# Feed-forward in four passes of 512 tokens, the first of them split over its weight blocks, in place of five passes

## What was changed

There are four passes of 512 tokens. The first takes 66 slots: blocks 0 to 21 on the first 256 tokens, blocks 22 to 43 on all 512, and blocks 0 to 21 again on the other 256. The state-space work is in five groups of 2, 2, 4, 4 and 4 token tiles; the second group lies in the first 22 slots of the first pass, the third in its slots 20 to 50, the fourth and the fifth beside passes two and three. Only the second group keeps TensorE's transposes. The weight rings have 7 places each, some of them lying over the hidden buffer or the buffers of the state-space part: 5 in the first 22 slots, then 3 for gate and 2 for up, in the last 22 slots of the first pass 5 and 4, in later passes 3 and 2. A weight block is asked for when the block ahead of it in its place is used up. In the last pass the last column group runs tiles 0 and 1 together, then 2, then 3.

```diff
-PASS = (256, 512, 512, 512, 256)
-NP = len(PASS)
-NO = tuple(n // 128 for n in PASS)
-OT = tuple(sum(NO[:i]) for i in range(NP))
+NP = 4
+PT = 4
+NTOK = 128 * PT
 BLK = 256
-RING = tuple(4 if n == 256 else 2 for n in PASS)
-
-FRONT = ((0, 1, 2, 3), (0, 1, 2, 3, 5, 6, 9, 10),
-         (0, 1, 3, 4, 6, 7, 10, 11), (0, 1, 3, 4, 6, 7, 10, 11),
-         (0, 1, 3, 4))
-BUS = ((5, 7), (5, 7, 10, 14), (6, 9, 12, 16), (6, 9, 12, 16), (6, 9))
-BACK = ((11, 15), (11, 15, 19, 23), (12, 16, 20, 24), (12, 16, 20, 24),
-        (12, 16))
-LASTSLOT = (24, 32, 34, 34, 26)
+
+GN = (2, 2, 4, 4, 4)
+NG = len(GN)
+GO = tuple(sum(GN[:i]) for i in range(NG))
+BESIDE = (None, 0, 0, 1, 2)
+LEAD = GN[0]
+
+ENTER = 22
+NS = (HB + ENTER, HB, HB, HB)
+S0 = tuple(sum(NS[:i]) for i in range(NP))
+
+FRONT = (None, (0, 1, 2, 3), (20, 21, 23, 24, 26, 27, 30, 31),
+         (5, 6, 8, 9, 11, 12, 15, 16), (5, 6, 8, 9, 11, 12, 15, 16))
+BUS = (None, (5, 7), (26, 29, 32, 35), (11, 14, 17, 21), (11, 14, 17, 21))
+BACK = (None, (11, 13), (33, 36, 39, 42), (18, 21, 25, 29),
+        (18, 21, 25, 29))
 
 QD = 2
-OFF = (0, 5, 5, 6)
-
-
-
-
-WD0_ISSUE = ((25, 29, 33, 37), (30, 33, 37, 40), (30, 33, 37, 40),
-             (31, 34, 37, 40), ())
-WD0_CONV = ((30, 34, 38, 42), (34, 37, 41, 44), (34, 37, 41, 44),
-            (35, 38, 41, 44), ())
-DGS = ((0, 1, 2, 3),) * 4 + ((3, 0, 1, 2),)
+
+
+WD0_ISSUE = ((44, 47, 51, 55), (30, 33, 37, 40), (30, 33, 37, 40), ())
+WD0_CONV = ((50, 54, 58, 62), (34, 37, 41, 44), (34, 37, 41, 44), ())
+DGS = ((0, 1, 2, 3),) * 3 + ((3, 0, 1, 2),)
 
 L4_ROOT = 1
-L4_APPLY = ((2, 3, 5, 6),) * 4 + ((2, 4, 11, 13),)
+L4_APPLY = (2, 3, 5, 6)
+
+WG_AT = (185, 193, 165, 173, 90, 60, 68)
+WU_AT = (189, 197, 169, 177, 181, 64, 72)
+
+
+def slot(p, i):
+
+    if p:
+        return i, 0, NTOK
+    if i < ENTER:
+        return i, 0, 256
+    if i < HB:
+        return i, 0, NTOK
+    return i - HB, 256, NTOK
+
+
+def hb_done(p, hb):
+
+    return S0[p] + hb + 1 + (HB if p == 0 and hb < ENTER else 0)
+
+
+def places():
+
+    gate, up = [], []
+    for n in range(S0[-1] + NS[-1]):
+        if n < ENTER:
+            gate.append(n % 5)
+            up.append(n % 5)
+        elif n < ENTER + 2:
+            gate.append(2 + n - ENTER)
+            up.append(2 + n - ENTER)
+        elif n < HB:
+            gate.append((4, 0, 1)[(n - ENTER - 2) % 3])
+            up.append(n % 2)
+        elif n < NS[0]:
+            gate.append((5, 6, 1, 4, 0)[(n - HB) % 5])
+            up.append((5, 6, 0, 1)[(n - HB) % 4])
+        else:
+            gate.append((1, 4, 0)[(n - NS[0]) % 3])
+            up.append((0, 1)[(n - NS[0]) % 2])
+    return gate, up
...
+    x1last = x1t + [vf32(109, 2048), vf32(117, 2048)]
...
-    wgb = [vbf(185, 2048), vbf(193, 2048), vbf(165, 2048), vbf(173, 2048)]
-    wub = [vbf(189, 2048), vbf(197, 2048), vbf(169, 2048), vbf(177, 2048)]
+    wgb = [vbf(at, 2048) for at in WG_AT]
+    wub = [vbf(at, 2048) for at in WU_AT]
...
-        return 4 if q % 2 == 1 or q == 0 else 0
+        return 0 if q == 3 else 4
...
+        def front_and_back(q):
+            for j in range(8):
+                if j in (4, 5):
+                    u_tile(q, j + 2)
+                transpose_a(q, j)
+                if j in (0, 1):
+                    u_tile(q, j + 4)
+            for k in range(4):
+                x1_store(q, k)
+                transpose_x(q, k)
...
+        q_.wait_ge(xn_ok, LEAD)
+        q_.wait_ge(xn_dve, LEAD)
+        for b in range(2):
+            q_.wait_ge(x1_out[b], 16)
+        for j in range(2, 4):
+            u_tile(1, j)
+        for j in range(2):
+
+            q_.wait_ge(a_app, fi0(1) + j + 1)
+            u_tile(2, j)
+        for k in range(2):
+            x1_store(1, k)
+
+        q_.wait_ge(xn_ok, GO[2])
+        for b in range(2):
+            q_.wait_ge(x1_out[b], 32)
+        for j in range(2, 4):
+            u_tile(2, j)
+        front_and_back(2)
+        q_.wait_ge(x1_ok, 2 * PT)
+        x1_load(0, 0)
+        x1_load(0, 1)
...
+        def gate_weights(n):
+            hb = slot(*in_pass(n))[0]
+            if gate_at[n] >= 5:
+                g.wait_ge(bu_mm, 2 * PT)
+            g.dma_start(wgb[gate_at[n]][:, :],
+                        d_in["wg"][hb, :, :]).then_inc(
+                            wg_in[gate_at[n]], 16)
+
+        def up_weights(n):
+            hb = slot(*in_pass(n))[0]
+            if up_at[n] in (5, 6):
+                g.wait_ge(bu_mm, 2 * PT)
+            g.dma_start(wub[up_at[n]][:, :],
+                        d_in["wu"][hb, :, :]).then_inc(
+                            wu_in[up_at[n]], 16)
+
+        def asked_at(at, n):
+
+            before = slot_before(at, n)
+            if before is None:
+                return n - 5 if n < HB else n - 3
+            return before
...
+            for i in range(NS[p]):
+                n = S0[p] + i
+                for m in range(max(n + 1, 5), total):
+                    if asked_at(gate_at, m) == n:
+                        g.wait_ge(g_mm, n + 1)
+                        gate_weights(m)
+                for m in range(max(n + 1, 5), total):
+                    if asked_at(up_at, m) == n:
+                        g.wait_ge(u_mm, n + 1)
+                        up_weights(m)
...
-            n_tok = PASS[p]
-            if p < QD:
-                wait_evac(t, jobs_through(p) - 1, 0)
-                wait_evac(t, jobs_through(p) - 1, 1)
+            if p == 0:
+                wait_evac(t, tj["x", LEAD - 1], 0)
+                wait_evac(t, tj["x", LEAD - 1], 1)
             else:
-                t.wait_ge(xnt_in, xnt_count(OT[p] + NO[p] - 1))
-            for hb in range(HB):
-                n = p * HB + hb
-                b, use = wuse[p, hb]
-                t.wait_ge(wg_in[b], 16 * use)
-                if hb == 0 and p >= 1:
-                    t.wait_ge(e_st, s2n(p - 1, 2, NO[p - 1] - 1))
+                t.wait_ge(xnt_in, xnt_count(PT * p + PT - 1))
+            for i in range(NS[p]):
+                n = S0[p] + i
+                hb, c0, c1 = slot(p, i)
+                gb, ub = gate_at[n], up_at[n]
+                if p == 0 and i == ENTER:
+                    wait_evac(t, tj["x", PT - 1], 0)
+                    wait_evac(t, tj["x", PT - 1], 1)
+                t.wait_ge(wg_in[gb], 16 * uses_of(gate_at, n))
+                if i == 0 and p >= 1:
+                    t.wait_ge(e_st, s2n(p - 1, 2, PT - 1))
                 if n >= 2:
                     t.wait_ge(h_ok, n - 1)
                 for kt in range(16):
-                    mm = t.matmul(ffn_bank(p, 2 * hb)[:, 0:n_tok],
-                                  wgb[b][:, kt * 128:(kt + 1) * 128],
-                                  xnt[p % 2][:, kt * n_tok:(kt + 1) * n_tok],
+                    mm = t.matmul(ffn_bank(p, 2 * i)[:, 0:c1 - c0],
+                                  wgb[gb][:, kt * 128:(kt + 1) * 128],
+                                  xnt[p % 2][:, kt * NTOK + c0:
+                                             kt * NTOK + c1],
                                   start=(kt == 0), stop=(kt == 15))
                     if kt == 15:
                         mm.then_inc(g_mm, 1)
...
+        for tiles in ((0, 1), (2,), (3,)):
             for hb in range(HB):
                 r, o = hb // 11, hb % 11
-                if o == 0:
+                if o == 0 and tiles[0] == 0:
                     t.wait_ge(wdz, 4 * (wdn(p, 3) - 1) + r + 1)
-                mm = t.matmul(s2_bank_ap(p, 3, ti),
-                              Hbuf[:, hb * PASS[p] + ti * 128:
-                                   hb * PASS[p] + (ti + 1) * 128],
-                              wdp[r][:, o * 512:(o + 1) * 512],
-                              start=(hb == 0), stop=(hb == HB - 1))
-                if hb == HB - 1:
-                    mm.then_inc(s2_done, 1)
```

More of the change, by code:

```diff
@@ L239, in build_program @@
     res_out = [sem(f"res_out{i}") for i in range(2)]
-    wg_in = [sem(f"wg_in{i}") for i in range(4)]
-    wu_in = [sem(f"wu_in{i}") for i in range(4)]
+    x1_tail = [sem(f"x1_tail{i}") for i in range(2)]
+    tail_out = [sem(f"tail_out{i}") for i in range(PT)]
+    wg_in = [sem(f"wg_in{i}") for i in range(7)]
+    wu_in = [sem(f"wu_in{i}") for i in range(7)]
     wd_in = [sem(f"wd_in{i}") for i in range(4)]
@@ L293, in tile_buf, with home, col_tile @@
         return row_tile(j) if own_tile(j) else 2 + j % 2
+    def home(q):
+        return (0, 0, 1, 2, 3)[q]
+    def col_tile(q, k):
+        return GO[q] + k - PT * home(q)
     uuse = {}
     ucnt = [0, 0, 0, 0]
-    for q in range(NP):
-        for j in range(2 * NO[q]):
+    for q in range(NG):
+        for j in range(2 * GN[q]):
             ucnt[tile_buf(j)] += 1
             uuse[fi0(q) + j] = (tile_buf(j), ucnt[tile_buf(j)])
[L302 to L310, removed]
+    tj = {("a", 0): 0, ("a", 1): 1, ("a", 2): 2, ("a", 3): 3, ("x", 0): 4,
+          ("x", 1): 5}
+    for s in range(NS[0]):
+        for j in range(2 * GN[1]):
```

(245 more changed lines are left out.)

187 lines of the change are left out of this document (90 added, 97 removed).

## The program it belongs to

```python
# x = u, (4, 4096, 2048) float32
x = x + layernorm(ssm(layernorm(x)))      # layer norms without weights, eps 1e-5
x = x + layernorm(ffn(layernorm(x)))

def ssm(u):     # 32 complex states, scanned along the 4096 tokens
    Bu = einsum('bld,nd->bln', u, B_bar)
    _, xs = associative_scan(op, (a, Bu), axis=1)
    return 2 * real(einsum('bln,dn->bld', xs, C_tilde)) + D * u

def ffn(x):     # 8-bit weights, HID = 5632, DIM = 2048
    gate = silu(((wq_gate - 128) * s_gate) . x)
    up   = ((wq_up - 128) * s_up) . x
    return ((wq_down - 128) * s_down) . (gate * up)
```

## The kernel as it stood

| | |
|---|---|
| time, median of 3 runs | 1989.45 us (1989.13 to 1990.62) |
| span of the profiled execution, slowest core | 1991.0 us |
| spans of the 8 cores in it | 1969.7 to 1991.0 us |
| TensorE busy (PE) | 1914.7 us, 96% |
| VectorE, ScalarE, GpSimd busy | 35%, 15%, 22% |
| moved by DMA | 444.37 MB, mean 223 GB/s |
| chain that ended last | PE 88%, DMA 6%, DVE 3%, issue 2% |

### Profiler output for the unedited kernel

The page is one execution under the profiler, slowest core; times in us unless marked ns, Lnnn a source line. Parts: engine busy times, 40 slices in busy tenths (PEclk is TensorE's granted clock), DMA queues, the critical chain, the costliest instruction groups (busy, mean ns, idle before and its releaser), DMA issues.

```text
span 1991.0 us, 27772 instructions; the slowest of 8 cores (1969.7 to 1991.0 us)
## 1 busy us (share of the span) xinstructions
PE 1914.7 (96%) x10544; PEld 1026.9 (52%) x10544; DVE 696.0 (35%) x1034; ACT 305.0 (15%) x361; POOL 430.3 (22%) x716
## 2 busy tenths in 40 slices
PE   3899999999999999999999999999999999999997
PEld 2788744444444444444444444444444444488853
DVE  6667232444441222344453122332241122232124
ACT  4534100221110000222111000022010000021101
POOL 6345210231321100123222100023121110033300
PEclk9899999999999999999999999999999999999999
DMA  9789986885677432798569544286467544299955
GB/s 282 260 274 349 360 303 218 243 225 181 183 262 246 159 145 88 263 257 209 167 213 293 193 157 163 80 323 189 139 207 258 197 159 145 88 334 411 304 200 200
DMA packets 150368, 444.37 MB, mean 223 GB/s; under 512 B 72672, under 2 KB 72672, under 8 KB 130400
## 3 DMA queue, kind: packets, MB, share of 16 engines
q0 software_dynamic: 74736, 341.87, 50.4%
q1 hardware_dynamic: 75504, 100.73, 17.4%
HBM read 224.71 MB, written 33.55 MB: 130 GB/s over the span
## 4 chain that ended last, share of the span: by engine, by line
PE 88%; DMA 6%; DVE 3%; issue 2%; ACT 1%; POOL 0%; DVEq 0%; ACTq 0%; POOLq 0%; SPq 0%
PE ps L1194 30%; PE ps L1152 28%; PE ps L1164 28%; DMA arena<-wg 3%; DMA arena<-wu 2%; PE ps L1029 1%; DVE arena L1296 1%; PE ps L1064 1%; PE ps L1211 1%; DMA arena<-u 0%; DVE arena L1370 0%; PE ps L976 0%; DMA arena<-wd 0%; DVE arena L1450 0%; DVE arena L1463 0%
## 5 line engine op out<-in xcount | busy, mean ns | idle before, releaser
L1152 PE MATMUL ps<-arena 128*128 128x512 bf16 (+1 forms) x3520 | 651.5, 339 | 13.6 <-DMA arena<-wg 12.3
L1164 PE MATMUL ps<-arena 128*128 128x512 bf16 (+1 forms) x3520 | 649.5, 338 | 7.0 <-DMA arena<-wu 6.7
L1194 PE MATMUL ps<-arena 128*128 128x512 bf16 x2728 | 589.6, 379 | 0.0
L1152 PEld LDWEIGHTS ps<-arena 128*128 128x128 bf16 x3520 | 345.7, 98 | 284.7 <-issue 22.2
L1164 PEld LDWEIGHTS ps<-arena 128*128 128x128 bf16 x3520 | 344.4, 98 | 275.6 <-issue 14.5
L1194 PEld LDWEIGHTS ps<-arena 128*128 128x128 bf16 x2728 | 267.0, 98 | 321.4
L1502 DVE SCALAR_TENSOR_TENSOR arena<-ps,arena 128x512 bf16<-128x512 f32 (+1 forms) x220 | 141.5, 643 | 731.9 <-PE ps L1164 730.2
L947 ACT ACTIVATE arena<-ps,arena 128x512 bf16<-128x512 f32 (+1 forms) x220 | 132.3, 601 | 1510.9 <-PE ps L1152 1510.7
L645 POOL DMA_DIRECT2D arena<-wg x220 | 124.4, 565 | 600.4 <-PE ps L1152 508.2
L1511 DVE TENSOR_SCALAR arena<-arena 128x5632 bf16<-128x5632 bf16 x76 | 123.8, 1629 | 316.9 <-DMA arena<-wd 316.8
L650 POOL DMA_DIRECT2D arena<-wu x220 | 124.3, 565 | 473.4 <-PE ps L1164 468.5
(11 more groups left out here) (135 smaller groups left out, 491.7 us busy)
## 6 DMA issues: line engine op xcount, KB each, us to landing
arena<-wg POOLq DMA_DIRECT2D x220, 512.0 KB, 5.1
arena<-wu POOLq DMA_DIRECT2D x220, 512.0 KB, 4.8
arena<-wd POOLq DMA_DIRECT2D x76, 1408.0 KB, 6.0
arena<-uprev SPq DMA_DIRECT2D x16, 1024.0 KB, 9.5
arena<-u SPq DMA_DIRECT2D x16, 1024.0 KB, 12.6
x1sp<-arena SPq DMA_DIRECT2D x16, 1024.0 KB, 5.8
arena<-x1sp SPq DMA_DIRECT2D x16, 1024.0 KB, 9.3
out<-arena SPq DMA_DIRECT2D x14, 1024.0 KB, 6.7
```

Source lines behind the costliest of these rows:

```text
L1152: mm = t.matmul(ffn_bank(p, 2 * hb)[:, 0:n_tok], wgb[b][:, kt * 128:(kt + 1) * 128], xnt[p % 2][:, kt * n_tok:(kt + 1) * n_tok], start=(kt ...
L1164: mm = t.matmul(ffn_bank(p, 2 * hb + 1)[:, 0:n_tok], wub[b][:, kt * 128:(kt + 1) * 128], xnt[p % 2][:, kt * n_tok:(kt + 1) * n_tok], start ...
L1194: mm = t.matmul(s2_bank_ap(p, dg, ti), Hbuf[:, hb * n_tok + ti * 128: hb * n_tok + (ti + 1) * 128], wdp[r][:, o * 512:(o + 1) * 512], star ...
```

## Timing with the edit

Slower: a run takes 1.1% more time than it did.

The changed kernel takes 2012.62 us (median of 4 runs, 2011.18 to 2016.42): it is slower, 1.011 times the kernel before (95% interval 1.0097 to 1.0124). Ratios compare undisturbed runs only.

The account below looks back on a forecast made before the run. TensorE, busy for 96% of the span, was taken to bound the kernel, so time is its work plus idle: 1989 - 7 - 1 - 6 + 5 = 1980 us, rounded, range 1965 to 1992 us.

Parts of the forecast that it names:

- Work: 7 us less for matmuls and transposes: TensorE's work: about 2 us from fewer 256-token block pairs, 5.3 us from tiles moved to DMA transposes; -7 us.
- The last pass no longer waits for its down pieces: Last pass: a quarter of the down projection takes twice as long, so its piece is not waited for; -1 us.
- A third gate place: Second and third pass: about 9 us lost in each to weights and slower clock; a third comes back, -6 us for both.
- 5 us at the new edge, slot 22: First pass, second pair of tiles normalized within 22 slots: VectorE slips and TensorE's wait at slot 22, charged +5 us.
- A loss in the short slots "like before": First pass on 256 tokens: weights at 92% DMA share as before, a like loss of some 5 us, no change in sum.
- a way to the slow side: Norm chain misses slot 22 by some 15 us and the short third stage stalls another 8 us: 1998 us.

## Review

### Why the prediction was wrong

The prediction said 1980 us, range 1965 to 1992, and faster; the kernel got slower by 1.1%. The main cause of the outcome: the change laid DMA transposes over slots of 256 tokens, where weights are wanted fastest, and over the first down weights. One transpose took 34 us there, and TensorE stood for 23.0 us behind it. With just two transposes (the normalized rows of tiles 6 and 7) given to TensorE, the ratio to the kernel before fell from 1.011 to 1.0027.

- **Work: 7 us less for matmuls and transposes. Right.** TensorE's busy time fell from 1914.7 to 1907.6 us. A gate or up product takes 1.75 us on 256 tokens and 3.45 us on 512, before and after.
- **The last pass no longer waits for its down pieces, 1 us. Right.** The 1.3 us wait there is gone.
- **A third gate place gives back 6 us of weight waits. Wrong.** With two places again the ratio was 1.0115 against 1.011, no difference. In passes two to four TensorE waited 13.2 us for gate weights with two places and 13.0 us for up weights with three: the wait went to the stream that still had two. The loss it was taken from was misread as well: 9 us in each of two passes was expected to shrink, but the trace before has 325 - 318.3 = 6.7 us in the second pass and 9.7 us in the third.
- **5 us at the new edge, slot 22. Too much.** The first 512-token product started 0.2 us behind the last of 256; TensorE was busy for 89.8 of the 90 us ahead of it. The close spacing on VectorE cost nothing there.
- **A loss in the short slots "like before", some 5 us, and so no change in the sum. This step failed.** The prediction compared the new third stage, the last 22 slots of the first pass on 256 tokens, with the old first pass by slot length and DMA share (92%). But in the old first pass the group beside the slots was transposed on TensorE, and the last pass had no group beside it. Short slots and DMA transposes had never met. In the third stage they did, with the down pieces: the core moved 291 GB/s during the transpose and 415 GB/s right behind it. With the two transposes taken out the same stretch ran at 406 GB/s, and TensorE waited 5.2 us for weights in it, the size that the prediction had expected. With the transposes left and the down pieces asked for later, the 23 us wait went too (ratio 1.0047): tile 6's transpose, for which ScalarE waits, took 9.4 us. Tile 7's, which no SiLU waits for, still took 28.3 us there, with no down piece asked for in its first 20 us. So either one out ends the long wait, but a slow transpose does not need the down pieces. The prediction had a stall of the third stage, of 8 us, only as a way to the slow side, together with a normalization chain 15 us late at slot 22; that chain was in time.
- **The spacing of the back steps was not priced.** The back steps are the product with C and what follows it. The third group's tiles are two steps, six slots, apart where buffers are shared; before it was eight. GpSimd's skip product (D * u, 4.05 us) is issued five slots behind the earlier step, so VectorE came to it before it was done, and TensorE waited 9.5 us ahead of the product with C, where this wait had been 2.1 us. With the first two back steps a slot earlier the ratio fell to 1.0065, 9 us less.

The order on ScalarE alone is not the cause, though the chain of waits points there. Tile 7's rows were written into the buffer of tile 6, ahead of a SiLU. With a buffer of their own SiLU did not wait, and TensorE waited 18.6 us for weights in the same stage instead; the ratio stayed at 1.0111. A part of that came from GpSimd, which waited 9.4 us for a late store before it could ask for more; how large a part stays open.

The two repairs together, transposes and spacing, gave 0.9954, which is 1980.3 us: what the prediction had summed, although with 2 x 0.89 us of TensorE's transposes added, no gain from the third place and no loss at slot 22. Its terms for the last two, -6 and +5 us, cancel nearly, so that the same number comes out is luck.

A likely reason why the transpose is so slow beside weights is in the packets; no run changed their sizes or the queues, so it is argued and not shown. While the transpose ran, the weights' queue sent 1858 packets of 4.6 KB on average and the other queue 2177, nearly all small. The Trainium skill, page DMA: Bandwidth & Descriptors, section Queues, rings and completion order, says that a DMA engine serves its queues in turn, a packet each. The trace fits this: 1858 to 2177 is near one for one. With two transposes given to TensorE the packets under 512 B fell from 84288 to 80128, so one transpose makes 2,080. An estimate by turns: while the other queue is never empty, a transpose lasts as long as 2,080 packets of 4.6 KB, 9.6 MB, which at 291 GB/s is 33 us; 34 us were measured. The rate is that of the same 34 us, so this shows only that the figures agree with each other. With more room, transposes pass faster: in the kernel before, in slots of 512 tokens, they took 6.0 us in the median from 400 to 480 us (199 GB/s) and 12.7 us from 880 to 920 us (227 GB/s).

### What to carry to other kernels

Before a stage is called "like" an earlier one, list what else moves in it: here weights and down pieces that cost 5 us by themselves cost 23 us with DMA transposes laid over them, and transposes on TensorE at 0.89 us a tile were the cheaper way. A slow transfer costs only what waits for it: 28.3 us with no SiLU behind it made no wait of TensorE longer than 4.7 us. When a wait is found behind an in-order engine, give that engine its own buffer once as a test: if the wait moves to another engine, as it did here, the order alone is not the cause. A deeper ring for one of two streams that are used in turn gave nothing here while the other stayed as it was.

### What the runs showed of the hardware that was not expected

A DMA transpose beside a busy weight queue took 34 us, against a median of 6.0 us in a stretch with room, and the whole core moved 291 GB/s while it ran and 415 GB/s right behind it. After TensorE's 23 us of waiting its first product took 3.57 us in place of 1.75 us. The granted clock in that product was 0.50, the lower of the two levels (1.2 in place of 2.4 GHz); it was 1.00 again from 388.8 us on.
